# Cosine attention and causal tiles on 32 partitions of the packed stack, and loops written out

### What does this kernel compute?

```python
x = x + feature_linear_attention(layernorm(x))     # spherical features, 32 per head
x = x + prototype_ffn(layernorm(x))                # two nearest of 32 prototypes
x = x + cosine_attention(layernorm(x))             # the third layer
x = x + prototype_ffn(layernorm(x))
x = x + causal_linear_attention(layernorm(x))      # the fifth layer
x = x + expert_choice_ffn(layernorm(x))            # 8 experts, capacity T // 8
x = x + rotary_attention(layernorm(x))             # keys and queries of width 8 + 32
x = x + expert_choice_ffn(layernorm(x))

# cosine attention
Qn = Q / jnp.maximum(jnp.linalg.norm(Q, axis=-1, keepdims=True), EPS)
Kn = K / jnp.maximum(jnp.linalg.norm(K, axis=-1, keepdims=True), EPS)
scores = jnp.einsum('bhqd,bhkd->bhqk', Qn, Kn) / jnp.sqrt(jnp.float32(dk))
attn = jax.nn.softmax(scores, axis=-1)
head_outs = jnp.einsum('bhqk,bhkd->bhqd', attn, V)  # then a gate and a projection

# causal linear attention, per head, q and k after elu + 1
S = S + kt[..., :, None] * vt[..., None, :]
z = z + kt
num = jnp.einsum('bhi,bhij->bhj', qt, S)
den = jnp.sum(qt * z, axis=-1, keepdims=True)
y_t = num / (den + EPS)
```

### What was edited?

The query spread `Qz`, its clearing and its DMAs go. A score matmul of head j of a group now reads only the 32 partitions of that head, of keys and of queries, straight from `KQ`. The cosine stage gets a new schedule: score tiles come in groups of three in two halves of six PSUM banks; one exponential covers three tiles (128 x 1536) and writes to a ring of 12 tiles in the freed memory; value products read `vaug` (9 columns a head) instead of a padded copy made by GpSimd. In the causal stage the score tiles of the four heads of a group go to four different banks, and the masked tiles are read in that order. All remaining register loops are written out in Python, so that every wait and address is a constant.

```diff
 class Steps:
     def wait(self):
-        v = self.base + self.n
-        self.eng.wait_ge(self.sem, v if self.reg is None else self.reg * self.per + v)
+        self.eng.wait_ge(self.sem, self.n)
...
-        Qz = BIG[:, H * T:2 * H * T].rearrange("p (h t) -> p h t", h=H)
+        BTILES = 3
+        PRING = 4 * BTILES
+        BGROUPS = -(-HG * HG * NC * NT // BTILES)
+        pring = big_words(64, PRING, CT)
...
-            def spread_queries(n):
-                sp.wait_ge(qz_clear, 1)
-                with sp.Fori(0, NC) as c:
-                    sp.wait_ge(kq_ready, c * 4 + (16 * n + 4))
-                    for j in range(HG):
-                        rows = slice(32 * j, 32 * j + 32)
-                        sp.dma_start(Qz[rows, j:H:HG, bass.ds(c * CT, CT)],
-                                     KQ[rows, :, 0, bass.ds(c * CT, CT)]).then_inc(qz_ready, 16)
...
+            def attend_cos():                                  # TensorE
+                def block_scores(a):
+                    if a >= 2:
+                        pe.wait_ge(bexp_ready, a - 1)
+                    for n in range(BTILES * a, min(BTILES * (a + 1), HG * HG * NC * NT)):
+                        v, j = n // HG, n % HG
+                        g, qc, kt = v // (NC * NT), v // NT % NC, v % NT
+                        rows = slice(32 * j, 32 * j + 32)
+                        mm = pe.matmul(ps[n % (2 * BTILES)], KQ[rows, g, 1, kt * P:(kt + 1) * P],
+                                       KQ[rows, g, 0, qc * CT:(qc + 1) * CT], start=True, stop=True)
+                    mm.then_inc(bscore_psum, 1)
+
+                def weigh(v):
+                    i, kt = v // NT, v % NT
+                    pe.wait_ge(bexp_ready, (HG * v + HG - 1) // BTILES + 1)
+                    if kt == 0 and i > 0:
+                        pe.wait_ge(bsum_copied, i)
+                    for j in range(HG):
+                        mm = pe.matmul(ps[6][32 * j:32 * j + VW, :], vaug[:, kt, i // NC * HG + j, :],
+                                       pring[:, (HG * v + j) % PRING, :], start=(kt == 0), stop=(kt == NT - 1))
+                    mm.then_inc(bsum_psum, 1)
+                    if kt == 3 and i > 0:
+                        sums_transposed(i - 1)
...
+                block_scores(0)
+                block_scores(1)
+                v = 0
+                for a in range(BGROUPS):
+                    if a + 2 < BGROUPS:
+                        block_scores(a + 2)
+                    if (HG * v + HG - 1) // BTILES == a:
+                        weigh(v)
+                        v += 1
+                sums_transposed(HG * NC - 1)
...
             def tile_scores(t):                                # causal, TensorE
-                here = bass.ds(t * P, P)
+                here = slice(t * P, (t + 1) * P)
                 pe.wait_ge(amask_ready, t + 1)
-                for h in range(H):
-                    g, j = h // HG, h % HG
-                    mm = pe.matmul(ps[g][:, j * P:(j + 1) * P], KQ[:, g, 1, here], Qz[:, h, here], start=True, stop=True)
+                for g in range(HG):
+                    for j in range(HG):
+                        rows = slice(32 * j, 32 * j + 32)
+                        mm = pe.matmul(ps[j][:, g * P:(g + 1) * P], KQ[rows, g, 1, here], KQ[rows, g, 0, here],
+                                       start=True, stop=True)
                 mm.then_inc(cs_psum, 1)
...
-            def attend(n, scale):                              # ScalarE
-                with act.Fori(0, HG) as g:
...
-                                act.activation(probs[:, kt % 2, 2 * half:2 * half + 2, :],
-                                               banks[:, 2 * (u % 3):2 * (u % 3) + 2, :], ACT.Exp, scale=scale).then_inc(exp_done, 1)
+            def attend_cos():
+                for a in range(BGROUPS):
+                    first = BTILES * a
+                    n = min(BTILES, HG * HG * NC * NT - first)
+                    act.wait_ge(bscore_psum, a + 1)
+                    if first >= PRING:
+                        act.wait_ge(bsum_psum, (first + n - 1 - PRING) // HG + 1)
+                    half = BTILES * (a % 2)
+                    act.activation(pring[:, first % PRING:first % PRING + n, :], banks[:, half:half + n, :], ACT.Exp,
+                                   scale=1.0 / (S_COS * S_COS * DH ** 0.5)).then_inc(bexp_ready, 1)
...
-                with dve.Fori(0, ROUNDS) as r:                 # one of the loops
-                    steps.enter(r, 7)
+                for r in range(0, ROUNDS):
```

More of the change, by code:

```diff
@@ L53, in __init__ @@
         self.eng, self.sem = eng, sem
-        self.base, self.n, self.reg, self.per = 0, 0, None, 0
+        self.n = 0
     def done(self, ins):
@@ L160, in hybrid_kernel @@
         RK = BIG[:, H * T:2 * H * T].rearrange("p (h t) -> p h t", h=H)
-        vgrp = W4K[:, 0:4, :].rearrange("p a (t h w) -> p (a t) h w", h=HG, w=32)
         osb = W4K[:, 4, :]
@@ L308, in hybrid_kernel @@
         wb_in, wc_in, wr_in, wm_in = sem("wb_in"), sem("wc_in"), sem("wr_in"), sem("wm_in")
-        qz_clear = sem("qz_clear")
         gate_psum = sem("gate_psum")
@@ L314, in hybrid_kernel @@
         kq_ready = sem("kq_ready")
-        qz_ready = sem("qz_ready")
+        bsums_clear = sem("bsums_clear")
+        bscore_psum = sem("bscore_psum")
+        bexp_ready = sem("bexp_ready")
+        bsum_psum = sem("bsum_psum")
+        bsum_copied = sem("bsum_copied")
+        boT_psum = sem("boT_psum")
+        boT_taken = sem("boT_taken")
         gmean_ready = sem("gmean_ready")
@@ L320, in hybrid_kernel @@
         wo_ready = sem("wo_ready")
-        vgrp_ready = sem("vgrp_ready")
         v_ready = sem("v_ready")
[L323 to L329, removed]
         cmin_ready = sem("cmin_ready")
@@ L451, in _ @@
                 sp.dma_start(dst[:, :], A[name].partition_broadcast(P)).then_inc(wr_in, 16)
-            spread_queries(0)
             sp.wait_ge(var_ready, 4)
@@ L455, in _ @@
             sp.dma_start(c_wo[:, :], A["c_wo"]).then_inc(wc_in, 16)
-            spread_queries(1)
             load_experts(5)
@@ L509, in _ @@
                                pattern=[[DH, H], [0, VW]], channel_multiplier=-1).then_inc(consts, 1)
[L510 to L523, removed]
             pool.wait_ge(v_ready, 2 * NC)
-            with pool.Fori(0, NT // 2) as i:
+            for i in range(0, NT // 2):
                 for b in range(2):
@@ L628, in transpose_cos @@
                 pe.wait_ge(kq_ready, c * HG + (NC * HG * n + HG))
[L630 to L685, removed]
@@ L688, in _, with sums_transposed @@
-            pe.sem_inc(pv_done, 2)
-            pe.sem_inc(stackT_psum, HG)
+            pe.sem_inc(stackT_psum, HG)
+            def attend_cos():
[20 more added lines that the diff above has]
+                        sums_transposed(i - 1)
+                def sums_transposed(i):
+                    pe.wait_ge(bsum_copied, i + 1)
+                    if i > 0:
+                        pe.wait_ge(boT_taken, i)
+                    for b in range(4):
+                        mm = pe.transpose(ps[7][:, b * P:(b + 1) * P], osb[:, b * P:(b + 1) * P], ident[:, :])
+                    mm.then_inc(boT_psum, 1)
+                block_scores(0)
[8 more added lines that the diff above has]
+                sums_transposed(HG * NC - 1)
@@ L726, in _ @@
             front(0, 1)
-            with pe.Fori(0, NC - 1) as c:
+            for c in range(0, NC - 1):
                 keys_chunk(c, True)
@@ L823, in _ @@
             pe.matmul(ps[7][:, 0:1], b_wg2[:, :], gmean[:, :], start=True, stop=True).then_inc(glogit_psum, 1)
[L824 to L827, removed]
+            pe.wait_ge(v_ready, NC)
+            pe.wait_ge(bsums_clear, 1)
+            attend_cos()
             pe.wait_ge(wo_ready, 1)
@@ L849, in _ @@
             front_left(4)
-            pe.wait_ge(qz_ready, 2 * 16 * HG * NC)
             def tile_scores(t):
-                here = bass.ds(t * P, P)
+                here = slice(t * P, (t + 1) * P)
                 pe.wait_ge(amask_ready, t + 1)
-                for h in range(H):
-                    g, j = h // HG, h % HG
-                    mm = pe.matmul(ps[g][:, j * P:(j + 1) * P], KQ[:, g, 1, here], Qz[:, h, here], start=True, stop=True)
+                for g in range(HG):
[3 more added lines that the diff above has]
+                                       start=True, stop=True)
                 mm.then_inc(cs_psum, 1)
@@ L874, in tile_out @@
                         h = g * HG + j
-                        mm = pe.matmul(ps[7][32 * j:32 * j + 32, cols], v_pad[:, b, h, :], amask[:, b, h, :],
+                        mm = pe.matmul(ps[7][32 * j:32 * j + 32, cols], v_pad[:, b, h, :], amask[:, b, j * HG + g, :],
                                        start=False, stop=True, skip_group_check=True)
@@ L887, in _ @@
             tile_scores(0)
[L888 to L894, removed]
+            for t in range(NT):
```

(99 more changed lines are left out.)

### What did one profiled run look like?

How to read it: one execution, slowest core, us unless ns; L and a number is a source line. 1 busy time by engine, 2 the same in 40 slices (tenths; PEclk the granted TensorE clock), 3 DMA queues, 4 the chain that set the end, 5 groups by cost and what they waited for, 6 DMA issues and landing times.

```text
span 2385.1 us, 35477 instructions
## 1 busy us (share of the span) xinstructions
PE 1965.6 (82%) x12872; PEld 868.1 (36%) x12872; DVE 1361.3 (57%) x2425; ACT 1404.5 (59%) x2010; POOL 82.5 (3%) x88
## 2 busy tenths in 40 slices
PE   4779579999999976596187668999999999997168
PEld 3476422222222255464165532222222222223146
DVE  5546710000000075366787778888888888863888
ACT  0004479999999932312065644777777777775046
POOL 3000000000000000013100000000000000000300
PEclk8769789999999987697598899999999999998589
DMA  1000000000000000101000000000000000001000
GB/s 46 0 14 0 18 18 0 0 0 0 0 0 0 0 5 0 35 0 36 0 1 5 1 0 1 1 1 1 1 1 1 1 1 1 1 1 36 0 1 18
DMA packets 15099, 14.78 MB, mean 6 GB/s; under 512 B 2496, under 2 KB 13088, under 8 KB 15008
## 3 DMA queue, kind: packets, MB, share of 16 engines
q1 hardware_dynamic: 15008, 13.56, 2.3%
HBM read 8.25 MB, written 1.05 MB: 4 GB/s over the span
## 4 chain that ended last, share of the span: by engine, by line
PE 62%; DVE 16%; ACT 10%; issue 9%; DMA 1%; ACTq 0%; DVEq 0%; SPq 0%
PE banks L957 10%; PE banks L911 10%; PE banks L919 8%; ACT probs L1157 6%; PE banks L663 5%; PE banks L640 5%; DVE W4K L1834 3%; PE banks L1016 3%; PE banks L612 2%; PE banks L1000 2%; DVE xn L1301 2%; DVE cnt L1700 1%; PE banks L784 1%; PE banks L563 1%; PE banks L1054 1%
## 5 line engine op out<-in xcount | busy, mean ns | idle before, releaser
L1834 DVE TENSOR_REDUCE W4K<-banks 128x1 f32<-128x1024 f32 x512 | 601.4, 1218 | 111.8 <-PE banks L919 111.8
L1260 ACT ACTIVATE probs<-banks 128x512 f32<-128x512 f32 x1024 | 530.1, 602 | 227.1 <-PE banks L911 225.2
L1157 ACT ACTIVATE probs<-banks 128x1024 f32<-128x1024 f32 x512 | 495.5, 1021 | 31.5 <-PE banks L663 16.3
L919 PE MATMUL banks<-BIG 128*128 128x512 f16 x1024 | 383.6, 381 | 23.0 <-DVE W4K L1834 21.6
L911 PE MATMUL banks<-BIG 128*128 128x512 f16 x1024 | 384.7, 382 | 6.5 <-ACT probs L1260 6.5
L640 PE MATMUL banks<-BIG 128*128 x1024 | 269.3, 383 | 9.0 <-DMA BIG<-BIG 5.0
L663 PE MATMUL banks<-probs,W4K 128*32 128x512 f32 x2048 | 272.7, 605 | 2.4 <-ACT probs L1157 2.4
L957 PE MATMUL banks<-probs,vaug 128*9 128x512 f32 x2048 | 267.7, 595 | 0.1
L911 PEld LDWEIGHTS banks<-BIG 128*128 128x128 f16 x1024 | 98.0, 97 | 304.7 <-ACT probs L1260 234.8
L1536 DVE COPY W4K<-banks 128x512 f32<-128x512 f32 x16 | 11.1, 692 | 303.2 <-PE banks L663 303.2
L640 PEld LDWEIGHTS banks<-BIG 128*128 x1024 | 88.6, 101 | 233.0 <-ACT probs L1157 134.2
(11 more groups left out here) (294 smaller groups left out, 2131.0 us busy)
## 6 DMA issues: line engine op xcount, KB each, us to landing
BIG<-BIG SPq DMA_DIRECT2D x32, 128.0 KB, 2.5
BIG<-in_m_w SPq DMA_DIRECT2D x2, 1024.0 KB, 5.8
BIG<-W4K SPq DMA_DIRECT2D x64, 1.0 KB
out<-X SPq DMA_DIRECT2D x1, 1024.0 KB, 5.1
a_proj<-in_a_proj SPq DMA_DIRECT2D x16, 1.0 KB
BIG<-in_f_B SPq DMA_DIRECT2D x1, 256.0 KB, 2.8
BIG<-in_f_A SPq DMA_DIRECT2D x1, 256.0 KB, 3.0
a_proj<-in_r_wr SPq DMA_DIRECT2D x1, 256.0 KB, 2.7
```

The costliest lines, as they stand in the source:

```text
L919: mm = pe.matmul(ps[4 + 2 * (slot % 2) + k % 2], RQ[:, h, q:q + P], RK[:, h, k * CT:(k + 1) * CT], start=True, stop=True)
L1157: act.activation(probs[:, kt % 2, 2 * half:2 * half + 2, :], banks[:, 2 * (u % 3):2 * (u % 3) + 2, :], ACT.Exp, scale=scale).then_inc(exp_ ...
L1260: act.activation(probs[:, v % 2, j, :], ps[n % 3], ACT.Exp, scale=1.0 / (S_ROT * S_ROT * (DH + RD) ** 0.5)).then_inc(rexp_ready, 1)
L1834: dve.tensor_reduce(mhalf[:, a, u:u + 1], banks[:, two:two + 2, :].rearrange("p b k -> p (b k)"), AX, ALU.max).then_inc(slot_taken, 1)
```

### How long did it take before?

| What | Value |
|---|---|
| Time, median of 3 runs (lowest, highest) | 2386.2 us (2385.11, 2387.24) |
| Profiled execution, its time and span | 2386.87 us, 2385.1 us |
| Busy, whole span | PE 1965.6, DVE 1361.3, ACT 1404.5, POOL 82.5 us |
| Stretch 316 to 850 us (cosine attention), 534 us | PE 524.62, ACT 499.05, DVE 25.83 us busy, PE clock 1.00 |
| Stretch 1000 to 1105 us (causal tiles), 105 us | PE 97.27, DVE 61.02, ACT 17.57 us busy, PE clock 0.95 |
| Stretch 1400 to 2170 us (rotary attention), 770 us | PE 739.08, DVE 617.36, ACT 538.52 us busy, PE clock 1.00 |
| Instructions | 35477 |

### What was predicted before the run?

ScalarE alone was to bound the cosine stage. Gains of 42 us there, 3 at the start, 22 causal and 18 from loops sum to 85 us, giving 2301 us; with a little for unseen waits, 2305 us, between 2275 and 2345 us.

### What happened to the run time?

Faster: a run takes 4.9% less time than it did.

The changed kernel takes 2269.15 us (median of 4 runs, 2267.1 to 2271.08), against 2386.61 us for the kernel before on the same chip. The ratio is 0.9509, with a 95% interval of 0.9492 to 0.9525. The prediction was 2305 us within 2275 to 2345 us: the direction was right and the gain was larger than the range allowed, 117 us instead of 81 us.

A forecast was written before the change was run, and what follows sets the result against it.

The forecast's parts named there:

- TensorE in the cosine stage: Cosine stage: scores and values fill TensorE; scores on 32 partitions leave ScalarE alone setting the stage, 42 us less.
- rough 350 us for TensorE: Cosine stage: TensorE's work after the change, with neighbouring heads' scores side by side and value products costing the same.
- how far one exponential overlaps the next: Cosine stage: 342 exponentials of 1536 columns at 1440 ns, each overlapping by some 30 ns, make 482 us.
- the dropped query copies: Start of the kernel: no longer copying the queries saves 3 us.
- The loops: Register loops: 6 us over 20 ranking turns, 12 us from layernorm, expert chunks and rotary stacking; 18 us in all.
- the causal stage's scores and DMA wait: Causal stage: scores fall from 27.7 to about 9 us and the copies' 6.2 us DMA wait goes, say 22 us together.
- The 0.35 us of a ranking turn: Ranking loop: register work per turn, of which some 0.3 us should go, 6 us over 20 turns.
- The way to slower: Cosine stage: small matmuls count as little work, clock falls to 1.2 GHz, kernel ends near 2500 us; slower: chance 0.09.

### Why the gain was right in direction and too small in size

The prediction was 2305 us, which is 81 us of gain, and the kernel gained 117 us.

**The main cause of the gain, TensorE in the cosine stage: right in kind.** The prediction said that scores and values filled TensorE, and that scores on 32 partitions would hand the stage to ScalarE. The cosine stage fell from 528.4 to 466.8 us. With scores multiplied over all 128 partitions again (each then a sum over four heads) and everything else of the change kept, the kernel took 47.7 us more, and TensorE's scores and values made 93% of its chain of waits in that stage. This is the largest single part of the 117 us. The Trainium skill, "TensorEngine Tiling (Array Packing)", section "When to Use Tiling", says that a contraction over 32 rows allows four tiles at once; and its section "PSUM Bottleneck" says that emptying PSUM may be the limit once tiling has sped up TensorE. The trace agrees on the second: ScalarE is busy for 459.1 of 463 us of the stage. On the first it shows half the busy time, 134.8 us for 269.3 us, with at most three tiles offered at once. The prediction's rough 350 us for TensorE in this stage was 388.48 us, still well under ScalarE's.

**The failed step: how far one exponential overlaps the next.** The prediction took the mean durations of the profile, 602 ns for 512 columns and 1021 ns for 1024, extended them to 1440 ns for 1536, took off some 30 ns of overlap, and reached 1.41 us per exponential and 482 us for 342 of them. The extension was right. An exponential of 1536 columns that stands alone is recorded for 1.45 us, as here in the kernel with full-width scores:

```profile
472.82 1.45 ACT L1124 ACTIVATE BIG<-banks 128x1536 f32<-128x1536 f32 x1 [0.76 <-PE banks L607]
```

The 30 ns were wrong. Where ScalarE is never starved, one exponential starts 1.33 us after the other, so about 0.12 us of each is hidden. The chain of waits of the changed kernel, 395 to 403 us, shows this pace and, behind it, the place where a chunk ends.

```profile
393.54 1.99 ACT BIG L1124 x2
...
397.53 1.88 ACT BIG L1124
399.41 0.05 issue
399.45 0.39 PE banks L607 x3
399.85 0.98 PE banks L617 x8
400.82 0.59 PE banks L628 x4
401.41 0.35 PE banks L607 x3
```

The entries at 393.54 and 397.53 us lie three exponentials apart, 3.99 / 3 = 1.33 us each. Then TensorE transposes a finished chunk's sums (L628) between its values and the next scores, and the chain runs through TensorE for 2.3 us; such places cost ScalarE little, 4.3 us of waits in the whole stage.

The rows of the kernel before showed a little of this: 512 exponentials with a mean of 1021 ns were busy for 495.5 us, 968 ns each, which is 53 ns of overlap and would have given 474 us. They could not show the rest, because there each exponential had in part waited for scores: 0.98 us each was TensorE's pace. The chain of waits of the kernel before, 400 to 480 us, has stretches that show it:

```profile
416.90 0.97 PE banks L640 x4
417.87 0.99 PE banks L663 x8
418.87 0.97 PE banks L640 x4
419.84 0.99 PE banks L663 x8
```

Scores and values of one key tile take 1.96 us with no break, which is two exponentials at 0.98 us. Other stretches of that chain run through ScalarE's instructions instead (32.8% of it, and 26.6% as `issue`), so by itself it leaves the two engines level. Two runs decide. With only the loops of the kernel before written out, the stage still took 525.3 us, and 97% of its chain was TensorE's matmuls. With 1024-column exponentials restored but scores left on 32 partitions, the exponentials ran at 469.6 / 512 = 0.917 us.

The profile is deceptive in the other direction as well: after the change the mean duration is 1705 ns, longer than the 1.33 us between starts, because an instruction that follows at once is recorded while the one ahead still runs. In a full stage the pace is busy time over count, 459.1 / 342 = 1.34 us; the mean is not it. The Trainium skill, "ScalarE: Activation LUTs", section "What ACT_TABLE_LOAD costs", gives 186 ns plus 0.833 ns per element for an activation with immediate scale and bias, and 93 ns of overlap back to back. By that, an estimate from the page, 1536 columns cost 1373 ns and the stage 470 us. The measured pace is some 40 ns below that, and the measurement decides.

This step was worth 19 us: the 482 us of the prediction compare with 459.1 us of exponentials and 4.3 us of waits, 463.4 us. The prediction's own figures, 527 us less 482 us, make 45 us, of which its sum took 42 without giving a reason. The stage fell by 61.6 us, of which 3.1 us are the loops'. The 3 us that the prediction expected from the dropped query copies, before the stage, came to 1.4 us beside the loops.

**What the prediction did not have: the clearing at the start.** The kernel before clears 64 KB per partition on GpSimd so that the spread queries have zeros beside them. The change drops the clearing, and the prediction gave it no price: a term of 9 us at nothing. These are the two lines of the kernel before, from its timeline of 0 to 42 us.

```profile
6.77 13.75 POOL L510 MEMSET BIG<- 128x16384 f32 x1
...
11.09 9.46 DVE L1287 TENSOR_SCALAR mean<-tmpa 128x16 f32<-128x16 f32 x1
```

VectorE's small operation stands still until the clearing ends, and the first layer's first feature product comes 9.1 us later than in the changed kernel; written-out loops alone do not move it. With only the clearing put back into the changed kernel, the time rose by 8.9 us. The Trainium skill, "SBUF — State Buffer", section "Who interferes with whom", says that VectorE and GpSimd share a port pair under an exclusive lock, that `tensor_scalar` can take it where its operands meet certain conditions, and that `tensor_tensor` with two inputs on chip contends only with GpSimd's reads. The trace agrees: during the clearing, which only writes, `tensor_tensor` took 0.18 us and `tensor_scalar` 9.46 us.

**The loops: right in kind, half the size in the sum.** The prediction gave 18 us to the loops and 22 us to the causal stage's scores and DMA wait. Written out alone, the loops gave 33.3 us. The 0.35 us of a ranking turn went as predicted, nearly 7 us over 20 turns. Missing was the price of addresses from a loop's register on short matmuls: in the causal stage 16 score matmuls of 128 columns took 1.46 us, and 2.10 us where the loop turned, but 0.91 us written out, and with only the loops written out the stage became 11.5 us shorter. The later move to 32 partitions took the busy time of the scores from 18.7 to 6.9 us and the stage only 7.5 us further. So the prediction credited to side-by-side scores what was to a good part the loops' doing. The two terms together, 18 + 22 us, compare with 33.3 us for loops, 7.5 us for the causal scores and 6.4 us for the stretch before them, where the wait for the DMA copies (6.2 us) stood.

**The way to slower did not happen.** The prediction gave a chance of 0.09 to a slower kernel, and named as the strongest way a fall of the granted clock, since matmuls with a quarter of the rows or nine columns might count as little work. The granted clock of the changed cosine stage is 0.99, against 1.00 before, and this although TensorE is busy for only 388.48 of 463 us there. Here is the row of the busy times of that stretch (stretch, us, then PE, PEld, DVE, ACT and POOL busy with counts, the granted clock, the DMA share and GB/s).

```profile
303.00:766.00 463.00, 388.48 (x3132) 70.22 (x3132) 19.04 (x46) 459.10 (x342) 0.00 (x0) 0.99 0.00 1
```

**Where the 117 us came from.** Loops alone 33 us (a run). Side-by-side cosine scores 48 us (a run with them undone). The clearing 9 us (a run with it put back). The remaining 27 us are read from the traces alone and not isolated: about 11 us for the cosine schedule (525.3 us with written-out loops in the old schedule, 514.4 us in the new one with full-width scores), 7.5 us in the causal tiles, 6 us before them, and 1.4 us before the cosine stage. The wide exponential's 9 us should come only once TensorE is relieved, and so lie inside the 48 us; no run has it beside full-width scores. The 11 us are not in the steady pace, which is 1.97 us per key tile in both schedules. They stand mostly where one head group of the old schedule ends, as in the chain of waits of the old kernel with its loops written out:

```profile
440.69 1.04 PE banks L655 x8
...
441.75 1.95 ACT probs L1149 x2
...
446.36 1.03 ACT probs L1149
...
448.04 1.00 PE banks L655 x8
```

From 440.69 to 448.04 us two key tiles take 7.35 us in place of 3.93 us, and so at all three changes of head group, 10 us together. There the old kernel issues no score tiles of the next group ahead, and the new one does.

### What carries over to other kernels?

Where two engines look level, price the stage after the change by what the remaining one costs when it is never starved; its present pace includes waits for the other, here 0.968 us for 0.917 us. Before writing off a large memset on GpSimd as free, look for VectorE operations that span its end. In a stage of small matmuls the written-out loop was worth 11.5 of 19.0 us, while the cosine stage with its long matmuls gained 3.1 us from it, so a loop should be judged by the matmuls inside it and not only by its turns.

### What was not expected of the hardware?

- A `tensor_scalar` of 128 x 16 elements took 9.46 us beside a 13.75 us clearing on GpSimd, and 0.17 us without it.
- Sixteen f16 matmuls of 128 x 128 took 1.46 to 2.10 us with register addresses and 0.91 us with constant ones, with about one 46 ns register operation per matmul in the trace of the first form.
- An exponential over 1536 columns in three banks is recorded for 1.45 us alone and came every 1.33 us in a row, which is 0.87 ns per column; one over 1024 columns came every 0.917 us, 0.90 ns per column.
- From their start to the next kind of matmul, three score tiles on 32 partitions each took 0.32 us, where three over 128 partitions took 0.75 us, and the granted clock stayed at 0.99.
